# Splitting row maxima with tensor_reduce, and summing some probabilities unfolded

## The edit

Three things in `row_attention`. The high and low parts of the row maxima are now made by three `tensor_reduce` instructions over one or two elements each, where a copy and a subtraction made them. In the loop with 256 keys the last head of the four is no longer folded by GpSimd: both halves of its tile go to the sum over the keys on TensorE. The same holds for all heads in the last round of the last chunk of each of the three loops. Signal counts follow.

```diff
+        row_max = sb("row_max", [P, 2, 2, 4, 2])
...
+            def raw(u):
+                chunk, r, j = u_step(u)
+                return rounds == 1 and j == R - 1 or chunk == len(chunks) - 1 and r == rounds - 1
+            folds_before = [sum(not raw(i) for i in range(u)) for u in range(total + 1)]
...
                     def sum_over_keys(n):
-                        pe.wait_ge(folded.sem, folded.at(n_steps * (n + 1)))
-                        for at in range(0, P, SLOT):
-                            last = weigh(ps[at:at + SLOT, 6, S:2 * S], ones[:, :], fold(n, at // slot), at, False, True)
+                        pe.wait_ge(folded.sem, folded.at(folds_before[n_steps * (n + 1)]))
+                        pe.wait_ge(probs_ready.sem, probs_ready.at(n_steps * (n + 1)))
+                        tiles = {j: [] for j in range(R)}
+                        for u in range(n_steps * n, n_steps * (n + 1)):
+                            _, r, j = u_step(u)
+                            if raw(u):
+                                tiles[j] += [prob(u)[:, half(0)], prob(u)[:, half(1)]]
+                            elif r == 0:
+                                tiles[j].append(fold(n, j))
+                        for i in range(max(len(v) for v in tiles.values())):
+                            for at in range(0, P, SLOT):
+                                mine = tiles[at // slot]
+                                if i < len(mine):
+                                    last = weigh(ps[at:at + SLOT, 6, S:2 * S], ones[:, :], mine[i], at, False,
+                                                 i == len(mine) - 1)
...
+                        if raw(u):
+                            continue
...
-                                act.wait_ge(folded.sem, folded.at(u - ring + 1))
+                                if raw(u - ring):
+                                    act.wait_ge(summed.sem, summed.at((u - ring) // n_steps + 1))
+                                else:
+                                    act.wait_ge(folded.sem, folded.at(folds_before[u - ring + 1]))
...
-                                m = negmax[:, chunk % 2, :, 0:R]
+                                m = row_max[:, chunk % 2, :, 0:R, :]
...
-                                chain(dve, dve_step, nc.vector.tensor_copy(hi, m))
-                                nc.vector.tensor_tensor(lo, m, hi, SUB).then_inc(*parts_ready.up())
+                                chain(dve, dve_step, nc.vector.tensor_reduce(hi, m[:, :, :, 0:1], AX, MAX))
+                                chain(dve, dve_step, nc.vector.tensor_reduce(m[:, :, :, 1], hi.unsqueeze(3), AX, MAX,
+                                                                             negate=True))
+                                with nc.allow_low_precision(reason="the low part of two, of an exact difference"):
+                                    nc.vector.tensor_reduce(lo, m, AX, ADD).then_inc(*parts_ready.up())
```

More of the change, by code:

```diff
@@ L926, in _ @@
                             if j == u_step(R * (u // R))[2]:
-                                pool.wait_ge(folded.sem, folded.at(R * (u // R)))
+                                pool.wait_ge(folded.sem, folded.at(folds_before[R * (u // R)]))
                             chain(pool, pool_step, nc.gpsimd.tensor_tensor(total_, total_, first, ADD))
@@ L961, in _ @@
                             dve.wait_ge(scores_ready.sem, scores_ready.at(n + 1))
-                            into = negmax[:, chunk % 2, r:r + 1, j] if rounds == 2 else negmax[:, chunk % 2, :, j]
+                            into = row_max[:, chunk % 2, r:r + 1, j, 0] if rounds == 2 else row_max[:, chunk % 2, :, j, 0]
                             scores = ps[:, n % 3, 0:Lk] if rounds == 2 else ps[:, n % 3, :].rearrange("p (t k) -> p t k", t=2)
```

## What the kernel has to compute

```python
a = softmax(einsum('bhsd,bhtd->bhst', q, k) * D ** -0.5, axis=-1)
if causal:                       # layer 1, first attention: masked after the softmax
    a = a * mask                 # so the sum of the softmax takes all keys
o = einsum('bhst,bhtd->bhsd', a, v)
```

## The kernel as it stood

| | |
|---|---|
| median of three runs (lowest, highest) | 995.46 us (992.65, 998.05) |
| profiled execution, own time | 996.65 us |
| profiled execution, span | 994.8 us |
| TensorE busy | 843.2 us, 85% |
| VectorE busy | 565.2 us, 57% |
| ScalarE busy | 426.9 us, 43% |
| GpSimd busy | 222.9 us, 22% |

### Profiler output for the unedited kernel

One profiled execution on the slowest core, in us unless ns is written; L12 is line 12 of the kernel. 1 busy time (PEld: TensorE's weight loads), 2 busy tenths in 40 slices (PEclk: granted clock), 3 DMA queues, 4 the chain that ended last, 5 costly groups with the idle time before them and its releaser, 6 DMA issues. The chain is left out here.

```text
span 994.8 us, 16236 instructions
## 1 busy us (share of the span) xinstructions
PE 843.2 (85%) x6194; PEld 498.4 (50%) x6194; DVE 565.2 (57%) x1251; ACT 426.9 (43%) x650; POOL 222.9 (22%) x291
## 2 busy tenths in 40 slices
PE   5897994857796699967998999998797996899898
PEld 2563442343564356643346366665444674244576
DVE  4695875755783478735422667774375214585412
ACT  4352773432442245624531444442355442377342
POOL 5200000000672059930000056656100400000000
PEclk9898997878876899989999999999999998999899
DMA  5740004023000000004002200000240300600000
GB/s 155 200 87 1 1 1 159 1 79 133 1 1 0 1 1 1 2 1 113 17 1 103 103 1 1 2 1 1 64 112 1 75 24 1 237 2 1 1 1 12
DMA packets 10349, 42.34 MB, mean 43 GB/s; under 512 B 2040, under 2 KB 6008, under 8 KB 8904
## 3 DMA queue, kind: packets, MB, share of 16 engines
q1 hardware_dynamic: 9968, 40.12, 13.2%
q10 hardware_dynamic: 304, 1.18, 0.4%
HBM read 37.10 MB, written 4.19 MB: 42 GB/s over the span
## 5 line engine op out<-in xcount | busy, mean ns | idle before, releaser
L294 PE MATMUL ps<-arena 32*128 32x256 f32 (+4 forms) x1472 | 249.7, 405 | 5.1 <-PEq L105 3.2
L294 PEld LDWEIGHTS ps<-arena 32*128 32x128 f32 (+2 forms) x1472 | 159.2, 165 | 53.7 <-DVE negmax L707 18.4
L707 DVE TENSOR_REDUCE negmax<-ps 128x1 f32<-128x512 f32 (+1 forms) x192 | 126.1, 687 | 41.5 <-PE ps L294 39.1
L964 DVE TENSOR_REDUCE negmax<-ps 128x1 f32<-128x512 f32 (+1 forms) x160 | 104.3, 685 | 48.8 <-PE ps L294 48.3
L294 PE MATMUL ps<-onesb 128*128 128x512 bf16 x226 | 77.2, 454 | 58.8 <-PEq L105 51.7
L946 ACT ACTIVATE probs<-ps 128x512 f32<-128x512 f32 x140 | 79.6, 597 | 106.8 <-PE ps L294 106.2
L690 ACT ACTIVATE probs<-ps 128x1024 f32<-128x1024 f32 x96 | 97.6, 1019 | 37.9 <-PE ps L294 37.4
L294 PE MATMUL ps<-xnT,weights_odd 128*128 128x512 f32 x160 | 73.8, 593 | 0.0
L977 DVE RECIPROCAL out_sb<-out_sb 128x256 f32<-128x256 f32 x32 | 55.8, 1744 | 27.3 <-ACT out_sb L952 27.3
L1694 ACT ACTIVATE probs<-ps,weights_odd 128x512 f32<-128x512 f32 x64 | 44.0, 687 | 58.7 <-PE ps L294 58.6
L294 PEld LDWEIGHTS ps<-onesb 128*128 128x128 bf16 x226 | 21.8, 109 | 94.3 <-issue 71.5
(11 more groups left out here) (266 smaller groups left out, 1248.9 us busy)
## 6 DMA issues: line engine op xcount, KB each, us to landing
weights_odd<-in_w_L1f SPq DMA_DIRECT2D x1, 5120.0 KB, 15.1
weights_odd<-in_w_L2f SPq DMA_DIRECT2D x1, 4954.0 KB, 15.6
weights_odd<-in_w_L3f SPq DMA_DIRECT2D x1, 4180.0 KB, 14.5
weights_even<-in_w_L1x SPq DMA_DIRECT2D x1, 3594.0 KB, 12.2
arena<-q_scratch SPq DMA_DIRECT2D x24, 96.0 KB
arena<-context_q_scratch SPq DMA_DIRECT2D x24, 96.0 KB
context_k_scratch<-yT SPq DMA_DIRECT2D x4, 384.0 KB, 3.8
weights_even<-in_w_L2x SPq DMA_DIRECT2D x1, 1056.0 KB, 8.0
```

Source lines behind the costliest of these rows:

```text
L294: return nc.tensor.matmul(out, lhsT, rhs, start=start, stop=stop, skip_group_check=skip)
L707: nc.vector.tensor_reduce(negmax[:, chunk % 2, t, j:j + per_bank], ps[:, n % 2, :].rearrange("p (a k) -> p a k", k=Lk), AX, MAX, negate=Tr ...
L964: nc.vector.tensor_reduce(into, scores, AX, MAX, negate=True).then_inc(*reduced.up())
```

## Timing with the edit

Change in run time: -1.2%.

The kernel after takes 982.25 us, the median of four runs (981.52 to 983.14), beside 994.06 us (992.28 to 998.05, four runs) for the kernel before: a ratio of 0.9876, 95% interval 0.9842 to 0.9911. That is 11.8 us less. The profiled execution took 981.52 us, its span is 979.7 us. The mean granted clock was 0.949 to 0.953 in the four executions of the kernel after, and 0.933 to 0.946 in 26 executions of the kernel before.

What follows compares the result with a forecast made beforehand. In the first loop VectorE and TensorE were taken to pace each other, with GpSimd almost without a gap. Savings of 12.7 us less 4.3 us of added waves, net about 8 us, gave 987.5 us, range 978 to 997.

Steps and rivals of the forecast that it cites:

- the long stall: First loop: one 4.80 us cast waiting for GpSimd held TensorE 3.67 us; removing it saves 3.7 us.
- the folds left out of GpSimd: Tiles GpSimd no longer folds: claimed to lie mostly off the path, with no saving of their own in the sum.
- the strongest way to the other side: Long cast a rarity of the profiled execution, or the multiply behind the reciprocal takes over its wait: about 998 us.
- a rarity of one execution: First loop: the 4.80 us cast occurs only in the profiled execution; then only added waves remain, about 998 us.
- the half clock behind it: First loop, until about 276.5: some 9.5 us of TensorE work at clock 0.50 after the cast; about 4.5 us saved.
- shorter splits: First loop: splitting row maxima without waiting saves about 0.5 us in each of perhaps five VectorE-limited chunks, 2.5 us.
- the second stretch at half clock: From 291 to 316 us, TensorE's clock at 0.50: an uncertain saving of 0 to 10 us, taken as 2.
- those waves: First loop: one more matmul wave for the sums in each of eight chunks, 0.43 us each, adds 3.4 us.
- two added waves at the end of the third loop: Third loop's last sums: two more waves where GpSimd had been done already, adding 0.9 us.
- the second loop's end: Second loop's last sums: a wait of 1.3 us traded for two waves, about no change.

## Review

### Why the time fell, and where the prediction was right and wrong

The main cause: in the loop of 256 keys one head in four is summed unfolded. That takes a quarter of the folds from GpSimd, which then keeps up with ScalarE, so VectorE no longer waits through a long run of GpSimd instructions (a cast of 4.80 us, which left TensorE idle for 3.67); and it gives TensorE more matmuls, one more wave of 0.43 us in each of eight chunks (a wave is one round that sums at most one tile of each head). With both, TensorE's granted clock is full to the loop's end. The unfolding alone, with the old copy and subtraction, takes the kernel from 995.41 to 983.45 us, as much as the whole change (994.06 to 982.25). Either half of it gives part: fewer folds without the added waves (the second half of each unfolded tile left out) 988.41 us, the added waves with all folds (one head summed twice) 990.19. The reductions alone give 992.99 us: they shorten the loop and its projection by 6.3 us, where the whole change takes off 13.75, and in the profiled execution 3.8 of the 6.3 do not reach the end.

- The prediction forecast 987.5 us, about 8 us less than before; 982.25 was measured, 11.8 us less than the 994.06 beside it. The direction held, but the sum was made of the wrong parts, so that the time came out near it is partly luck: for the reductions alone the same terms gave 977 to 984 us, and 992.99 was measured.
- It gave the end of the long stall (a cast of 4.80 us that held TensorE for 3.67) to the reductions, and called the folds left out of GpSimd mostly off the path. This is the step that failed. With the reductions and all folds, the multiply behind the reciprocal took 4.07 us and TensorE idled 3.12: what the prediction had named as the strongest way to the other side, for this change as a whole, is what the reductions do by themselves. With the copy and the subtraction and a quarter of the folds gone, no cast took over 0.67 us. As far as these runs show, what mattered was how long GpSimd ran without a pause, not which VectorE instruction met it: with all folds it had no idle time from 251.6 to 267.0 us, with a quarter of them gone it waited for ScalarE again at 259 us. Nor was the long cast a rarity of one execution, the other way that the prediction named: a second kernel with all folds had one of 4.81 us in the same chunk.
- It priced the stall at 3.7 us and the half clock behind it at 4.5, 8.2 together. A pause of 4.23 us on VectorE, put by hand into the same chunk of the kernel after, idled TensorE for 3.46 us, took its granted clock down to 0.50 from 266.9 to 270.3 us, and made the loop and its projection 5.6 us longer. The Trainium skill, TensorE: Matmul & The Clock Gate, section What's actually happening, says that the array's clock is gated down when it has been idle and released by activity; the trace agrees, with 1.00 before that pause, 0.50 behind it and 1.00 again while TensorE was busy. The mechanism is right; what one such stall costs is 5.6 us in that kernel, where the half clock lasted for 3.4 us. In the kernel before it lasted for 10.1 (until 277.2 us, where the prediction read 276.5), and what the stall cost there by itself was not measured.
- It took 0.5 us in each of five chunks from shorter splits, 2.5 us. A chunk did fall from 6.11 to 5.43 us in the later half of the loop, and the loop is 1.5 us shorter up to its last reciprocal; but the stretch up to the next normalisation is the same with the reductions (58.90 us) and without them (58.74), as the projection behind the shorter loop ran partly at half clock and its matmuls took 5.44 us in place of 3.81. This term is lost.
- It took 2 us from the second stretch at half clock (291 to 316 us; by the trace it ends at 314.8), within 0 to 10. That stretch is gone from the loop, and the added waves alone remove it: with every fold kept and the fourth head summed twice, the clock is 1.00 from 288 to 300 and the loop with its projection takes 66.00 us in place of 72.65.
- It charged 3.4 us for those waves. By the time of the whole kernel the sign is wrong: taking them away, with the folds still left out, made it 5.0 us longer (983.45 to 988.41). In the loop with its projection they were worth 2.9 us: 0.4 in the loop, where a chunk took 6.11 us either way, since VectorE set the pace there, and 2.5 in the projection, where without them the clock was 0.50. With every fold kept they were worth 6.65 us there. That they hold the clock by filling TensorE's gaps is a reading of these runs, not shown: with the waves and fewer folds the clock stayed full in the projection in one kernel and fell in the other.
- It charged 0.9 us for two added waves at the end of the third loop, where GpSimd had been done already: 0.86 was measured. At the second loop's end it forecast no change; the loop came out 0.5 us shorter.

What stays open: why VectorE gets in between two GpSimd instructions most of the time (waits of about 0.5 us) and in one chunk does not until GpSimd runs out of work; why the granted clock falls behind an idle time of TensorE in one execution and not in another; and why the unchanged stages behind the loops take 293 us in most of these runs but 295, 297 and 303 in three of them, where stretches of them ran at a lower clock.

### What to carry to other kernels

Where a VectorE instruction waits for a GpSimd that has fallen behind, lighten GpSimd first: here exchanging the one instruction that waited moved the wait to the next, from a cast of 4.80 us to a multiply of 4.07. Look for stretches in which GpSimd shows no idle time before any instruction, and take work off it until it waits for its input again. Before charging for extra matmuls, see whether TensorE sets the pace in that stretch: where another engine does, they can be free: here a chunk took 6.11 us with and without them.

### What the runs showed of the hardware that was not expected

- VectorE's wait is not bounded by one GpSimd instruction. The casts of 4.80 and 4.81 us lasted through some seven GpSimd instructions of 0.64 to 0.74 us each and ended within 0.1 us of the last of them, before a gap, in two kernels at the same place. The Trainium skill, SBUF — State Buffer, section Who interferes with whom, says that whoever comes first holds the shared pair for the whole instruction; the traces show waits that last through about seven instructions in a row.
- In the kernel with one head in four unfolded and the second half of its tiles left out of the sum, the granted clock fell to 0.50 at the end of the loop of 256 keys. TensorE had been busy there for 5.30 of 6.00 us (282 to 288) and then for 1.72 of 3.00 (291 to 294), with no idle time of more than 1.3 us up to there. With the second halves summed the clock stayed at 1.00, with 5.72 of 6.00 and then 2.69 of 3.00. The two runs differ in eight waves of matmuls.
- The same idle time did not always bring the clock down. TensorE sat idle for 3.19 us ahead of the projection in the kernel after and in the one with the unfolding alone; the clock fell to 0.50 behind it in the first and stayed at 1.00 in the second. What decides is not shown.
